# Last batch of a symmetric graph propagation: tiles turned while the degrees are computed, each kept in its own place, copied by two engines

### What does this kernel compute?

```python
Ws = 0.5 * (W + swapaxes(W, -1, -2))
A = sigmoid(U @ U.T)
K = Ws * A[None, :, :]
d = rsqrt(maximum(K.sum(axis=-1), 1e-12))
K = K * d[:, :, None] * d[:, None, :]
x = layernorm(x + w_scale * einsum('bnm,bmc->bnc', K, x), axis=-1, eps=1e-5)
```

### What does the change do?

The last batch no longer copies its turned tiles into the ring `back`, but over `a_store`, which nothing reads any more, each to its own place. Turns go to three places in turn (both pairs of `mirror` banks, and `turned`); of the 16 groups with tiles VectorE copies five and ScalarE eleven. The column sums and their turn (s0, s1) move from the step "last" into "end", with turns of tiles before, between and behind them. Two pairs of end stages change places. The result of batch 6 is turned into `turned`, and one of the four last stores is issued by the sync engine.

```diff
-END_STAGES = [both((0, 2)), both((0, 0), (2, 2)), [([], [(0, 1), (2, 3)])], [([(1, 2)], [(0, 3)])],
-              both((1, 3)), both((1, 1), (3, 3)), [([(0, 1), (2, 3)], [])], [([(0, 3)], [(1, 2)])]]
+END_STAGES = [both((0, 2)), both((0, 0), (2, 2)), [([(1, 2)], [(0, 3)])], [([], [(0, 1), (2, 3)])],
+              both((1, 3)), [([(0, 1), (2, 3)], [])], both((1, 1), (3, 3)), [([(0, 3)], [(1, 2)])]]
...
+END_TILED = [g for g, (_, tiles) in enumerate(END_GROUPS) if tiles]
+END_PLACE = {g: i % 2 if i < 4 else (i - 4) % 3 for i, g in enumerate(END_TILED)}
+END_COPIED_BY = {g: "DVE" if i in (1, 6, 8, 10, 12) else "ACT" for i, g in enumerate(END_TILED)}
...
-        g26 g27 m19 t15 g28 g29 g30 g31 s0 s1""",
+        g26 g27 m19 t15 g28 g29 g30 g31""",
     "end": """
-        t0 y0 g0 g1 t1 g2 g3 t2 t3 g4 g5 t4 g6 g7 t5 g8 g9 t6 g10 g11 t7 g12 g13 t8 g14 g15 g16 g17 t9 g18 g19
-        t10 g20 g21 h0 t11 g22 g23 t12 t13 g24 g25 g26 g27 g28 g29 t16 g30 g31 t17 g32 g33 g34 g35""",
+        t0 t1 s0 t2 s1 t3 t4 y0 g0 g1 g2 g3 t5 t6 t7 g4 g5 g6 g7 g8 g9 t8 t9 t10 g10 g11 g12 g13 g14 g15 t11 t14 t15
+        g16 g17 g18 g19 g20 g21 g22 g23 h0 t16 t17 g24 g25 g26 g27 g28 g29 g30 g31 g32 g33 g34 g35""",
...
+        def end_banks(g):
+            return turned if END_PLACE[g] == 2 else pair_banks(END_PLACE[g])
+        def end_tile(n):
+            return a_store[:, SB * n:SB * n + SB]
...
# VectorE, last batch
+                    copies = [g for g in END_TILED if END_COPIED_BY[g] == "DVE"]
+                    sum_rows(p)
+                    end_copy(copies[0])
+                    degrees(p)
+                    scale_x(p, 1 - parity, 0)
+                    scale_x(p, 1 - parity, 1)
+                    scale_d(p, 1 - parity)
+                    scale_y(q, parity)
+                    mean(q)
+                    end_copy(copies[1])
+                    end_copy(copies[2])
+                    end_copy(copies[3])
+                    variance(q)
+                    end_copy(copies[4])
...
# ScalarE, last batch
+            def end_step(p, parity):
+                q = p - 1
+                for i, g in enumerate(g for g in END_TILED if END_COPIED_BY[g] == "ACT"):
+                    if i == 2:
+                        root_degrees(p)
+                    end_copy(g)
+                    if i == 0:
+                        copy_y(q, 0, NB)
+                        copy_y(q, 1, NB)
+                        copy_column_sums(p, parity)
+                    if i == 7:
+                        root_variance(q)
+                    if i == 8:
+                        copy_y(p, 0, END_HALF_DONE)
+                        store(q)
+                end_squares_of(0)
+                end_root_of(0)
+                end_store(p, 0)
...
# TensorE, last batch
+            def end_turn_group(g):
+                if (before := end_place_before(g)) is not None:
+                    engine, count = end_copies(END_GROUPS[before][1][-1][0])
+                    pe.wait_ge(end_copied[engine], count)
+                if END_PLACE[g] == 2:
+                    pe.wait_ge(y_scaled, B - 1)
+                if g == 0:
+                    pe.wait_ge(s_ready, B * NC)
+                for i, (n, placed) in enumerate(END_GROUPS[g][1]):
...
```

More of the change, by code:

```diff
@@ L260, with end_copies, end_place_before @@
 ROOT_AT, STORE_AT = 18, 28
-END_STORE_AT = 14
-END_COPY_AT, END_SQUARE_AT, END_ROOT_AT, END_HALF_STORE_AT = (END_HALF_DONE + i for i in (1, 4, 6, 8))
+END_TILED = [g for g, (_, tiles) in enumerate(END_GROUPS) if tiles]
+END_PLACE = {g: i % 2 if i < 4 else (i - 4) % 3 for i, g in enumerate(END_TILED)}
+END_COPIED_BY = {g: "DVE" if i in (1, 6, 8, 10, 12) else "ACT" for i, g in enumerate(END_TILED)}
+END_GROUP_OF = {n: g for g in END_TILED for n, _ in END_GROUPS[g][1]}
+def end_copies(n):
+    g = END_GROUP_OF[n]
+    return END_COPIED_BY[g], sum(len(END_GROUPS[e][1]) for e in END_TILED if END_COPIED_BY[e] == END_COPIED_BY[g] and e < g) \
+        + n - END_GROUPS[g][1][0][0] + 1
+def end_place_before(g):
+    before = [e for e in END_TILED if e < g and END_PLACE[e] == END_PLACE[g]]
+    return before[-1] if before else None
 X_LOAD_AT = LOAD_OF[0, 0]
@@ L376, in propagate @@
         u_t_ready = sem("u_t_ready")
+        end_copied = {engine: sem(f"end_copied_{engine}") for engine in ("ACT", "DVE")}
         a_logits = sem("a_logits")
@@ L459, in mirrored_chunk, with end_piece @@
             return half_blocks(pair_banks(ring_pair(parity, "pair", c // 2))[:, :, at:at + CHUNKS[c][5] // 2])
+        def end_banks(g):
+            return turned if END_PLACE[g] == 2 else pair_banks(END_PLACE[g])
+        def end_tile(n):
+            return a_store[:, SB * n:SB * n + SB]
+        def end_piece(n):
+            g = END_GROUP_OF[n]
+            at, width = SB // 2 * (n - END_GROUPS[g][1][0][0]), sum(P * piece[3] for piece in END_GROUPS[g][1][n - END_GROUPS[g][1][0][0]][1])
+            return row_halves(end_tile(n)[:, 0:width]), half_blocks(end_banks(g)[:, :, at:at + width // 2])
         def w_blocks(m, row_block, first, end):
@@ L547, in _ @@
             all_steps(step)
+            sp.wait_ge(end_normed, 2)
+            first = KB * 3
+            sp.dma_start(node_rows(out[bass.ds(B - 1, 1), first * P:(first + KB) * P, :]),
+                         end_res[:, first:first + KB, :]).then_inc(end_stored, 16)
             sp.wait_ge(out_stored, 16 * (B - 1))
@@ L717, in scale_y @@
                 dve.wait_ge(d_scaled, q + 1)
-                dve.tensor_tensor(res[:, :, :], pair_banks(ring_pair(parity, "y")).rearrange("p l (t c) -> p (l t) c", c=C),
+                banks = pair_banks(ring_pair(parity, "y")) if q < B - 2 else turned
+                dve.tensor_tensor(res[:, :, :], banks[:, :, :].rearrange("p l (t c) -> p (l t) c", c=C),
                                   d_scale[parity][:, :].rearrange("p (t o) -> p t o", o=1).broadcast_to([P, NT, C]), ALU.mult)\
@@ L734, in variance, with end_copy @@
                 dve.reciprocal(var_inv[:, :], var[:, :]).then_inc(var_ready, 1)
+            def end_copy(g):
+                last = END_GROUPS[g][1][-1][0]
+                dve.wait_ge(s_turned, (B - 1) * NB + last + 1)
+                for n, _ in END_GROUPS[g][1]:
+                    place, tile = end_piece(n)
+                    dve.tensor_copy(place, tile).then_inc(end_copied["DVE"], 1)
             def finish(q, parity, bank):
@@ L770, in step @@
                     return
-                if has(b, 1) and not (has(b, 0) and has(b, 2)):
+                if has(b, 1) and not has(b, 0):
+                    copies = [g for g in END_TILED if END_COPIED_BY[g] == "DVE"]
[12 more added lines that the diff above has]
+                    end_copy(copies[4])
+                    dve.wait_ge(d_scaled, p + 1)
+                    dve.wait_ge(normed, q + 1)
+                    finish(p, 1 - parity, 0)
+                    return
+                if has(b, 1) and not has(b, 2):
                     sum_rows(p)
@@ L776, in step @@
                     scale_d(p, 1 - parity)
-                    if has(b, 2) and not has(b, 0):
-                        scale_y(q, parity)
                 for m in range(NP):
@@ L798, in step @@
                         variance(q)
[L799 to L803, removed]
             all_steps(step)
@@ L902, in end_store @@
                 act.wait_ge(end_normed, bank + 1)
-                for l in range(2):
+                for l in range(2 if bank == 0 else 1):
                     first = KB * (2 * l + bank)
@@ L906, in end_store, with end_copy @@
                                   end_res[:, first:first + KB, :]).then_inc(end_stored, 16)
+            def end_copy(g):
+                last = END_GROUPS[g][1][-1][0]
+                act.wait_ge(s_turned, (B - 1) * NB + last + 1)
+                for n, _ in END_GROUPS[g][1]:
+                    place, tile = end_piece(n)
+                    act.activation(place, tile, ACT.Copy).then_inc(end_copied["ACT"], 1)
+            def end_step(p, parity):
[16 more added lines that the diff above has]
+                end_store(p, 0)
             def step(b, parity):
@@ L916, in step @@
                     return
+                if not has(b, 0):
+                    end_step(p, 1 - parity)
+                    return
                 if not has(b, 1):
@@ L922, in step @@
                     root_degrees(p)
-                groups = GROUPS if has(b, 0) else END_GROUPS
                 order, rows = tensor_order(order_name(b)), 0
@@ L926, in step @@
                     if kind == "t":
-                        for n, placed in groups[item][1]:
-                            copy_back(p, 1 - parity, n, placed, groups[item][1][-1][0])
+                        for n, placed in GROUPS[item][1]:
+                            copy_back(p, 1 - parity, n, placed, GROUPS[item][1][-1][0])
                             if n == 1 and has(b, 2):
                                 copy_y(q, 1, NB)
```

(56 more changed lines are left out.)

### What did one profiled run look like?

One profiled execution on the slowest core, in us unless ns is written; L12 is line 12 of the kernel. 1 busy time (PEld: TensorE's weight loads), 2 busy tenths in 40 slices (PEclk: granted clock), 3 DMA queues, 4 the chain that ended last, 5 costly groups with the idle time before them and its releaser, 6 DMA issues.

```text
span 554.8 us, 14982 instructions
## 1 busy us (share of the span) xinstructions
PE 490.4 (88%) x5696; PEld 256.4 (46%) x5696; DVE 406.6 (73%) x768; ACT 346.3 (62%) x971; POOL 349.2 (63%) x331
## 2 busy tenths in 40 slices
PE   4999889997999799988999699979997999958982
PEld 4455345454554455444554354445544554524440
DVE  4678768678797689786998599869978798822033
ACT  4667856685676566774876467656676585734331
POOL 0368725774499829993799559973999389932100
PEclk9555579996899999998999799989999899969997
DMA  8679968989699979996899779996999789500100
GB/s 282 222 245 341 310 244 272 336 264 369 211 347 299 374 209 325 333 350 229 288 352 313 270 216 362 295 370 198 330 323 368 226 292 353 160 2 1 39 20 19
DMA packets 104983, 143.71 MB, mean 259 GB/s; under 512 B 39376, under 2 KB 39376, under 8 KB 104912
## 3 DMA queue, kind: packets, MB, share of 16 engines
q1 hardware_dynamic: 88208, 138.56, 73.5%
q10 hardware_dynamic: 16704, 4.20, 3.3%
HBM read 138.54 MB, written 4.19 MB: 257 GB/s over the span
## 4 chain that ended last, share of the span: by engine, by line
PE 72%; DMA 11%; issue 6%; DVE 5%; ACT 3%; SPq 1%; POOL 0%; DVEq 0%; ACTq 0%; POOLq 0%
PE y L1076 29%; PE mirror L1013 14%; DMA w_ring<-in_adj_dram 11%; PE turned L1068 10%; PE y L1084 8%; PE turned L1026 2%; PE y L979 2%; DVE mirror L661 2%; PE y L981 1%; PE turned L979 1%; DVE s_store L677 1%; ACT back L880 1%; PE turned L981 1%; SPq L541 1%; PE mirror L1049 1%
## 5 line engine op out<-in xcount | busy, mean ns | idle before, releaser
L618 POOL TENSOR_TENSOR colacc<-colacc,s_store 128x512 f32<-128x512 f32 (+1 forms) x224 | 259.8, 1160 | 59.5 <-DVE s_store L677 35.2
L661 DVE TENSOR_TENSOR mirror<-mirror,w_ring 128x512 f32<-128x512 f32 (+1 forms) x320 | 180.9, 611 | 56.6 <-PE mirror L1013 56.4
L1076 PE MATMUL y<-s_store,x_scaled 128*64 128x512 f32 (+3 forms) x640 | 205.9, 554 | 6.6 <-DVE x_scaled L705 6.6
L880 ACT ACTIVATE back<-turned 128x512 f32<-128x512 f32 x240 | 131.7, 594 | 127.4 <-PE turned L1068 125.1
L1084 PE MATMUL y<-back,x_scaled 128*64 128x512 f32 (+3 forms) x576 | 193.7, 548 | 0.0
L677 DVE TENSOR_TENSOR s_store<-mirror,a_store 128x512 f32<-128x512 f32 (+1 forms) x320 | 179.3, 602 | 19.0 <-PE turned L1068 15.8
L855 ACT ACTIVATE summed_row<-s_store 128x512 uint8<-128x512 f32 (+1 forms) x320 | 177.6, 565 | 1.9 <-DVE s_store L677 1.9
L1013 PEld LDWEIGHTS mirror<-ident,w_ring 64*128 64x128 f32 x2176 | 94.6, 152 | 83.0 <-issue 40.0
L1013 PE MATMUL mirror<-ident,w_ring 64*128 64x64 f32 x2176 | 116.1, 245 | 9.3 <-DVE s_store L677 5.8
L1068 PEld LDWEIGHTS turned<-ident,s_store 64*128 64x128 f32 x1920 | 72.7, 143 | 52.9 <-ACT back L880 26.4
L1068 PE MATMUL turned<-ident,s_store 64*128 64x64 f32 x1920 | 87.0, 231 | 6.5 <-ACT back L880 5.7
(11 more groups left out here) (69 smaller groups left out, 212.4 us busy)
## 6 DMA issues: line engine op xcount, KB each, us to landing
w_ring<-in_adj_dram SPq DMA_DIRECT2D x256, 512.0 KB, 7.1
x_in<-in_x_dram SPq DMA_DIRECT2D x8, 512.0 KB, 5.5
out_dram<-res ACTq DMA_DIRECT2D x7, 512.0 KB, 13.8
out_dram<-w_ring ACTq DMA_DIRECT2D x4, 128.0 KB, 2.1
res<-in_L_gnn_U_dram SPq DMA_DIRECT2D x1, 128.0 KB, 3.9
w_col<-in_L_gnn_w_scale_dram ACTq DMA_DIRECT2D x1, 0.5 KB, 3.3
```

The source lines that it names most:

```text
L618: pool.tensor_tensor(acc, acc, chunk, ALU.add).then_inc(cols_added, 1)
L661: dve.tensor_tensor(chunk, chunk, row_halves(w_blocks(m, k, col0 // P, KB)), ALU.add).then_inc(summed, 1)
L880: act.activation(row_halves(back[:, back_slot(parity, n), 0:width]), half_blocks(turned[:, :, at:at + width // 2]), ACT.Copy).then_inc(bac ...
L1076: pe.matmul(y[lane(J), J % 2, P * block0:SB], x_scaled[:, KB * I + k, :], s_store[:, at:at + SB - P * block0], start=first[J] == ("natural ...
```

### How fast was the old version?

| what | value |
|---|---|
| time, median of 3 runs | 552.35 us (549.85 to 555.3) |
| profiled execution | 557.01 us, span 554.8 us |
| PE busy | 490.4 us (88%) |
| DVE busy | 406.6 us (73%) |
| POOL busy | 349.2 us (63%) |
| ACT busy | 346.3 us (62%) |
| chain that ended last | PE 72%, DMA 11%, issue 6%, DVE 5%, ACT 3% |

### What did the forecast say?

TensorE was taken to bound the last batch, with idle time and slow clock to remove; savings of about 15.8 us, less 3 us for VectorE's late copies, gave 552.35 - 12.8, so 539.5 us, range 535.5 to 545.

### Faster or slower?

Change in run time: -3.0%.

| | before | after |
|---|---|---|
| time, median | 552.25 us (549.85 to 555.3, 4 runs) | 536.6 us (535.13 to 538.39, 4 runs) |
| ratio | 1 | 0.970 (95% interval 0.9653 to 0.9747) |
| profiled execution | 557.01 us, span 554.8 us | 535.13 us, span 533.0 us |

The change saves 15.65 us of 552.25 by the medians. The two profiled executions differ by 21.8 us of span; 4.1 us of that lie ahead of the step "end", in code that is the same in both (the last product of batch 6 ends at 485.76 us before and at 481.67 us after), and 17.7 us in the step "end".

The account below looks back on a forecast made before the run.

Parts of the forecast that it names:

- Products that ran one lane after the other: Last batch, groups whose turn comes just before: second kind of product waits for the copy, 2.6 us instead of 1.7; 3 us saved.
- Holes between turns: Last batch, one pair of banks: turn and ScalarE's copy in a chain, 1.1 us between turns; five holes, 6 us saved.
- Copies of VectorE that come late: Last batch: VectorE's copies stand behind its waits for GpSimd's residual and squares; 3 us given back.
- Turns moved ahead of the first product: Last batch: turns t1 to t4 already done by the first product, 0.65 us each, 2.6 us saved.
- First product: Last batch: first product near 493.7 instead of 495.4 us, 1.7 us saved.
- The clock: Last batch: if the shorter gap (about 1.9 us) keeps the clock up, first products run at full speed, 2.5 us saved.
- The tail: Last 10 us of the kernel (copy, turn, layer norm, store): stay as they are.
- The strongest way to the other side: VectorE's copies sit behind batch 6's mean and variance; TensorE waits three times for 5 us, clock falls again: 554 us.

### Why was the prediction right?

The forecast was 539.5 us with 535.5 to 545 as its range; the kernel took 536.6 us for 552.25, ratio 0.970 (0.9653 to 0.9747). The direction and the two main mechanisms (groups turned ahead lose the waits for their copies; the filled stretch before the first product starts them earlier) held. Four terms were mis-sized, one of them from a mis-read chain, and the mechanism given for the clock was too simple.

**The main cause: turned tiles are ready before their products, so that TensorE does not wait for a copy between the first and the last product.** In the last batch that stretch went from 49.12 to 34.50 us, with TensorE busy for 34.44 of them. With all of the change kept but each turn from the sixth group on put right before its own products, the stretch took 46.92 us and the kernel 552.06 us (ratio 0.9919 where the change has 0.970), so most of the gain was gone although the places, the second copying engine, and the clock at 1.00 in the degrees (the stretch from the column sums to the first product) were all there. That order is worse than the one before the change, in which six groups were turned one group ahead, so the 12.4 us lost in the stretch are not a measure of what the order gained. Read from the two profiles, the waits for copies account for 8.9 us of the 17.7 us that the last batch became shorter: 4.8 us in the lanes and 4.1 us between turns, below. About 3.0 us are the earlier first product, 2.3 us the turns moved ahead of it, 2.4 us the clock in the products; 1.1 us stay unassigned.

In what follows, natural products read a chunk as it is, back products read it turned and copied; they are the two lanes that TensorE can run side by side.

- **Products that ran one lane after the other.** The prediction read 2.6 us for a group that needs 1.7, since the back product waits for its copy and the natural products behind it wait too, and gave 3 us in all. The step is right and was sized too small: five groups before took 0.9 to 1.2 us too much, 4.8 us. TensorE's records show the order that does it: two natural products alone from 520.22, the first back product at 520.98, and the next turn at 522.84, 2.62 us after the first product. That agrees with the Trainium skill, "TensorE: Matmul & The Clock Gate", section "Step-by-step: what each phase is for", by which matmuls stay in program order and only weight loads are pulled ahead.

```profile
522.84 0.72 PE L1068 MATMUL turned<-ident,s_store 64*128 64x64 f32 x16
```

- **Holes between turns.** The prediction added up about 6 us of holes from the chain of waits. This step failed in part, as the chain was mis-read: it goes turn, copy, turn, and counts 1.07 us between the end of the turn at 509.33 and the turn at 511.22, but in that time TensorE ran the products of the group before and was idle 0.17 us. Set against 1.52 us of work (0.65 for a turn, 0.87 for its products) the period of 1.9 us loses 0.4 us. The real waits before were 1.2 us before the turn at 504.54, 1.2 us in three such periods, and 1.7 us before the turn at 532.04, 4.1 us in all where 6 were forecast.

```profile
504.54 0.46 PE L1068 MATMUL turned<-ident,s_store 64*128 64x64 f32 x8 [1.18 <-ACT back L880]
...
509.33 0.71 PE L1068 MATMUL turned<-ident,s_store 64*128 64x64 f32 x16
509.97 1.08 PE L1084 MATMUL y<-back,x_scaled 128*64 128x512 f32 x4
511.22 0.71 PE L1068 MATMUL turned<-ident,s_store 64*128 64x64 f32 x16 [0.17 <-ACT back L880]
...
532.04 0.46 PE L1068 MATMUL turned<-ident,s_store 64*128 64x64 f32 x8 [1.70 <-ACT back L880]
```

- **Copies of VectorE that come late.** 3 us were given back for these; none was lost, as TensorE was busy for 34.44 of the 34.50 us. VectorE's copies stand behind the mean and the variance of batch 6, but their products stand further back still. Nor was the second engine needed for more than one group: with ScalarE copying all the others the products took 34.44 us and the kernel 537.81 us, ratio 0.9686.
- **Turns moved ahead of the first product.** 2.6 us were predicted for the second to the fifth group of turns (t1 to t4). t3 has one tile, not two, so it is 56 transposes of 64 columns, 2.3 us.
- **First product.** It was forecast 1.7 us earlier and came 3.0 us earlier (9.67 us behind the last product of batch 6 before, 6.63 after). The time from the column sums to it is 4.11 us for 6.39; the rest is that the column sums began 0.76 us sooner after the last product of batch 6.
- **The clock.** The prediction said that the clock would stay up because the gap before the column sums shrinks, worth 2.5 us in the first products. The size held: before, the clock was 0.69 from 495.4 to 503.0 us, so about 2.4 us were lost there (an estimate, 31% of 7.6 us); after, it stayed at 1.00, and the pairs took 0.43 for 0.85 us. But a short gap is not what decides: with 72 useless transposes put into the gap of the kernel before, the gap was 1.09 us and the clock fell all the same, with TensorE busy 3.69 of the next 6.04 us; that kernel took 552.18 us where the kernel before took 555.18, ratio 0.996. What does decide it stays open: in the changed kernel TensorE was busy 3.65 of 4.11 us in the degrees and kept the clock, and with ScalarE as almost the only copying engine it was busy 4.85 of 5.17 us and lost it. With the gap left empty and the turns behind it, the changed kernel took 543.02 us, ratio 0.9781, so filling the gap is worth about 4.5 us in it; in that run's profile the clock was the smaller part, about 1.7 us (3.4 us at the lower level).
- **The tail.** The last copy, turn, layer norm and store were forecast as unchanged: 10.25 us before, 10.20 after. The store moved to the sync engine shows no gain.
- **The strongest way to the other side** was VectorE's copies stalling TensorE three times for 5 us. No such wait is in the trace.

The errors went both ways: 1.9 us too much for the holes, 1.8 us too little for the lanes, 1.3 us too little for the first product, 3 us wrongly taken off. That the first two cancel is luck. The others are 4.3 us too little, where the distance from 539.5 to 536.6 is 2.9 us: the profiles show 17.7 us saved in the last batch, the medians 15.65.

What it took to be ahead: turning each group just one group early in the kernel before, through its one pair of banks, gave 550.42 us (ratio 0.9926), a quarter of the gain. It paired the lanes (the products took 43.71 us) but six turns still waited for the copy of the turn before, 3.3 us together. Neither the lead through one pair of banks nor the places without the lead (0.9919) gave much more than a quarter; the rest came with both together, and with the turns before the first product that go with them. The reordered stages gave nothing: with the old order the changed kernel took 535.21 us, ratio 0.966. Left open is how the part of the places divides between the two more pairs of banks and the tiles' own room in the store of A, as neither was run alone.

### What carries over to other kernels?

When an in-order engine makes something that another engine must copy before it can be used, issue it several uses ahead, and give it as many places as are in flight: one more stage of lead through the same buffer gave 4 of 16 us here. Look at records that run one after the other where they could run in pairs; such a wait is hidden inside "busy" (TensorE counted as busy for 45.61 of 49.12 us here, and 4.8 us of that were lanes that ran one after the other). And do not add up pieces of the chain of waits as idle time of an engine: check in its own timeline what it did meanwhile.

### What did the runs show of the hardware?

The granted clock does not follow the length of the gap before it alone. The gap is TensorE's idle time before the column sums of the last batch. The first rows are windows of TensorE (us, busy and instructions, granted clock, DMA share, GB/s) in the changed kernel with ScalarE as almost the only copying engine:

```profile
483.40:485.50 2.10, 0.00 (x0) 1.00 0.00 0
...
487.20:489.00 1.80, 1.80 (x36) 0.50 0.00 0
```

Its instructions on TensorE are those of the changed kernel up to there. The column sums, with the idle time before them, in the changed kernel and in this one:

```profile
484.19 1.06 PE L1102 MATMUL turned<-colacc,ones 128*32 128x512 f32 x8 [1.37 <-issue]
...
485.54 1.79 PE L1098 MATMUL turned<-colacc,ones 128*32 128x512 f32 x8 [2.16 <-issue]
```

Behind the gap of 1.37 us the clock stayed at 1.00; behind 2.16 us it went to 0.50, that is 1.2 for 2.4 GHz, and was back by 490 us. But with 72 useless transposes in the gap of the kernel before it fell 2.2 us after a gap of 1.09 us, and in the changed kernel with its gap left empty it held for 6 us behind a gap of 2.29 us, and fell only at 493.4 us. In the kernel before it fell 0.9 us after the gap of 3.28 us and stayed at 0.50 until about 500 us, where the products at 0.85 us each were dense from 495.4 on. The Trainium skill, "TensorE: Matmul & The Clock Gate", section "What's actually happening", says that the gate knows two levels and that its transitions are not tied to the start of the kernel. The rows agree with the first (a whole window at one level shows 1.00 or 0.50); with the second they agree as far as almost the same list met it in two ways. In the kernel with almost one copying engine the fall cost 1.1 us in the degrees (5.17 for 4.11 us) and nothing in the products, little enough that its ratio, 0.9686, does not show it.

A fall comes elsewhere too. In the kernel before with the filled gap, TensorE was busy 0.38 of 2 us at 524 to 526 us, waiting for the tiles that stand behind ScalarE's squares, and then:

```profile
524.00:526.00 2.00, 0.38 (x14) 1.00 0.00 0
...
528.00:530.00 2.00, 2.00 (x10) 0.50 0.00 0
```

The kernel before had the same wait (1.70 us before the turn at 532.04) and kept 1.00, and so did the kernel before with each group turned one group early, with a wait of 2.04 us. So two executions of nearly the same list can differ by some us through the clock alone, and a difference of that size in one pair of profiles says nothing: here the profiles differ by 21.8 us, the medians by 15.65.
